# A second attention joined with its router and its experts in one block, the experts' products left in float32

## The chip, the cores and the metric

The kernel runs on one core of one Trainium2 chip. The core has five engines, each with its own instruction queue that it works through in order: TensorE (PE in the profile; PEld is its loading of weights), VectorE (DVE), ScalarE (ACT), GpSimd (POOL) and SyncE (SP), which here only issues transfers. Engines wait for each other through semaphores, and 16 DMA engines move the data. The metric is the device time of one execution in microseconds (us); the time before is the median of three runs.

## The reference

Four sublayers over x of shape 4 x 1024 x 256, each added to x, each on the layer norm of x: cross attention with 8 heads over a context of 77 rows, a feed-forward layer with the best 2 of 8 experts per batch, cross attention with 16 heads, and an expert-choice layer. The last two are what the change touches:

```python
scores = jnp.einsum('bqhd,bkhd->bhqk', q, k) * scale        # 16 heads, 77 keys
attn = jax.nn.softmax(scores, axis=-1)
out = jnp.einsum('bhqk,bkhd->bqhd', attn, v).reshape(B, Nq, h * dh)
return out @ Wo + bo
...
logits = jnp.einsum('bsd,de->bse', x, Wg) + bg              # 16 experts
probs = jax.nn.softmax(logits, axis=-2)                     # over the 1024 rows
vals, idx = jax.lax.top_k(jnp.transpose(probs, (0, 2, 1)), 64)
tok = x[bidx, idx]                                          # 64 rows per expert and batch
h = jax.nn.relu(jnp.einsum('bekd,edo->beko', tok, w1) + b1b)
h = jax.nn.relu(jnp.einsum('bekd,edo->beko', h, w2) + b2b)
h = jnp.einsum('bekd,edo->beko', h, w3) + b3b
outputs = jnp.zeros((B, S, O), x.dtype).at[bidx, idx].add(h * vals[..., None])
```

An expert takes its 64 best rows of each batch, so the router needs the logits of all 1024 rows of a batch before anything can be chosen.

## The kernel before

There are four phases, one after another, each closed by a barrier over all engines: `attention_phase` (a0), `ffn0_phase` (f0), `attention_phase` again (a1) and `expert_choice_phase` (f1). x stays in on-chip memory as 32 tiles of 128 rows, 8 per batch.

**Second attention.** Its 16 heads go in two groups of 8, so there are 8 passes (batch and group) of 8 tiles, 64 units. Keys and queries are folded into one matrix G per pass, values and output weights into one matrix V. Products are made in a fast float32 format in three parts: both operands are split into a high part and a rest, and high x high, rest x high and high x rest are summed. Unit u goes through the engines in steps s = u, u+1, ...; the program is written out by hand, and in each step each engine does in this order:
- PE: the transposed input of a later unit (`prep`, only in passes where the tile is new), `scores(s)` (12 products of 308 columns, L502), one piece of the next pass's G or V (`setup`, L280 to L293, in steps 0, 2, 4, 5 and 6 of a pass but not in the last), `probs_transpose(s-2)` (5 transposes, L512 and L514), `attend(s-3)` (15 products of 256 columns, L524).
- VectorE: statistics of a finished tile, `residual(s-4)` (L630), sum and reciprocal of unit s-1 (L617, L622), `score_max(s)` (L605), the rest of a `setup` piece, `score_sub(s)` (L612).
- ScalarE: copies of `prep` and `setup`, `normalise` (L355, the layer norm of a tile that `prep` will turn two steps later), `probT_copy(s-2)` (four copies, L563 and L566), `exp(s)` (L557).
- GpSimd: `normalise_probs(s-1)` (L699), `probT_lo(s-2)` (L705), which is what `attend` waits for, and after a batch `rstd` (L717), a power of -0.5.

`scores(u)` waits for `score_sub(u-2)`, so it may run before `exp(u-1)`.

**Router and experts.** After the barrier VectorE and GpSimd normalise all 32 tiles (L1425), SP sends them to memory as `xn_rows` in four transfers of 1 MB and x to the output in another four, PE turns each tile (L1537) and ScalarE copies it; `logits(b)` (L1472) follows a batch. VectorE takes the logits over (L1654) and picks the 64 best of each half in 8 rounds (L1658 to L1664); halves are merged through PE (L1478) and a dozen short VectorE instructions (L1670 to L1709), which give the row numbers (`rows`, L1687). GpSimd then gathers the rows of 6 experts (L1730, two indirect transfers per expert), and for each expert waits for its result and adds it into the output (L1738, two indirect transfers that add), each behind the same half of the expert before, then gathers for the sixth expert on. PE turns an expert's rows (L1485) and makes three layers (L1506 and L1513, L1506 and L1513, L1528), the products again in three parts: the weights are split by ScalarE (`w_hi`, L1566) and by GpSimd (`w_lo` of the first four, L1747) or VectorE (the others, L1627), the inputs and hidden values by ScalarE (L1571 to L1578) and VectorE (L1632, L1636). `weigh` (L1644) scales the result.

Of the kernel before, what the change touches and what calls it, by code (L numbers as in the profile page):

```python
# [21 lines left out]
P = 128  # L22
# [5 lines left out]
DH = 64  # L28
# [19 lines left out]
class Program:  # L48


    def __init__(self, nc, ctx):
# [20 lines left out]
        self.const_in, self.bias_in = self.sem("f1_const_in"), self.sem("f1_bias_in")  # L72
# [23 lines left out]
    def load_choice_constants(self, sp, wg_in, bg_in, first_row_in, b1_in, b2_in, b3_in):  # L96

        sp.dma_start(self.wg[:], wg_in.rearrange("(c p) e -> p c e", p=P)).then_inc(self.const_in, 16)
        sp.dma_start(self.bg[:], bg_in).then_inc(self.const_in, 16)
        sp.dma_start(self.first_row[:], first_row_in).then_inc(self.const_in, 16)  # L100
        for n, bi in enumerate((b1_in, b2_in, b3_in)):
            sp.dma_start(self.bias[:, n, :], bi.to_broadcast([P, E1])).then_inc(self.bias_in, 16)
# [14 lines left out]
def attention_phase(pr, name, heads, kT, vT, bo_in, load=None, choice_constants=None):  # L117
# [29 lines left out]
    with ExitStack() as ctx:  # L147
# [47 lines left out]
        tail_zeroed, power_set, pad_zeroed = sem("tail_zeroed"), sem("power_set"), sem("pad_zeroed")  # L195
# [162 lines left out]
        with nc.Block() as block:  # L358
# [60 lines left out]
            def _(act):  # L419
# [10 lines left out]
                act.wait_ge(tail_zeroed, 1)  # L430
# [16 lines left out]
            def _(dve):  # L447
                dve.memset(en[:], 0.0).then_inc(pad_zeroed, 1)
# [13 lines left out]
            @block.gpsimd  # L462
            def _(pool):
                pool.memset(vtail[:], 0.0).then_inc(tail_zeroed, 1)
                pool.memset(power[:], -0.5).then_inc(power_set, 1)
                pool.wait_ge(power_set, 1)
# [857 lines left out]
def expert_choice_phase(pr, y_out, xn_dram, w1_in, w2_in, w3_in):  # L1324

    nc = pr.nc
    Q = B // 2
# [5 lines left out]
    TB = 4  # L1333
    ROUNDS = K1 // 8
    POOL_TILES = (2, 5, 7)
    with ExitStack() as ctx:
        def sb(nm, shape, dt=F32):
            return ctx.enter_context(nc.sbuf_tensor(f"f1.{nm}", shape, dt))

        def sem(nm):  # L1340
            return pr.sem(f"f1_{nm}")
# [6 lines left out]
        def raw(e):  # L1348
            return pr.stage[:, (e % 2) * WC:(e % 2) * WC + WC]

        rows = sb("rows", [P, Q, E1], U32)
        gatew = sb("gatew", [P, Q, E1])
        w_hi = sb("w_hi", [P, R, WC], F32R)
        w_lo = sb("w_lo", [P, R, WC], F32R)
        wg, bg, first_row, bias = pr.wg, pr.bg, pr.first_row, pr.bias
        const_in, bias_in = pr.const_in, pr.bias_in
        lg = sb("lg", [P, CHK])
        left = sb("left", [P, CHK])
        ex = sb("ex", [P, CHK])
        vals = sb("vals", [P, K1])  # L1360
        idx = sb("idx", [P, K1], U32)
        nmax = sb("nmax", [P, 1])
        tot = sb("tot", [P, 1])
        wide = sb("wide", [P, 4, P])
        pick = sb("pick", [P, HB])
        upper_s = sb("upper_s", [P, 4, HB])
        diff = sb("diff", [P, HB])
        diff_picked = sb("diff_picked", [P, HB])
        best = sb("best", [P, HB])
        nmax_all = sb("nmax_all", [P, HB])  # L1370
        e_arg = sb("e_arg", [P, 3, HB])
        e_val = sb("e_val", [P, 3, HB])
        z_half = sb("z_half", [P, 2, HB])
        z = sb("z", [P, HB])
        rz = sb("rz", [P, HB])
        yo = sb("yo", [P, R, Q, D])


        with ExitStack() as early:
            xn = early.enter_context(nc.sbuf_tensor("f1.xn", [P, B * NT, D], F32))  # L1380
            xT = early.enter_context(nc.sbuf_tensor("f1.xT", [P, 2, KD, S], F32))
        a_his = sb("a_hi", [P, 3, 2, KD * GT], F32R)
        a_los = sb("a_lo", [P, 3, 2, KD * GT], F32R)
        act_fs = sb("act_f", [P, 2, 2, KD * GT])
        xg = sb("xg", [P, XR, Q, D])

        def a_hi(n, e):
            return a_his[:, n, e % 2, :]

        def a_lo(n, e):  # L1390
            return a_los[:, n, e % 2, :]

        def act_f(n, e):
            return act_fs[:, n, e % 2, :]

        xn_dve, xn_pool, xn_sent = sem("xn_dve"), sem("xn_pool"), sem("xn_sent")
        tr_done, xT_copied, logits_done = sem("tr_done"), sem("xT_copied"), sem("logits_done")
        raw_in = [sem("raw_in0"), sem("raw_in1")]
        w_hi_done, w_lo_pool, w_lo_dve = sem("w_hi_done"), sem("w_lo_pool"), sem("w_lo_dve")
        step, vals_done, nmax_done, exp_done = sem("step"), sem("vals_done"), sem("nmax_done"), sem("exp_done")  # L1400


        wide_act, wide_idx, wide_turned = sem("wide_act"), sem("wide_idx"), sem("wide_turned")
        args_done, choice_made = sem("args_done"), sem("choice_made")
        x_written = sem("x_written")
        xg_in = [sem(f"xg_in{s}") for s in range(XR)]
        in_T, in_hi, in_lo = sem("in_T"), sem("in_hi"), sem("in_lo")
        h_done, relu_done, h_hi, h_lo = ([sem(f"{nm}{n}") for n in range(2)]
                                         for nm in ("h_done", "relu_done", "h_hi", "h_lo"))
        y_done, y_ready = sem("y_done"), sem("y_ready")  # L1410
        added = [sem(f"added{q}") for q in range(Q)]

        lg_bank = pr.bank[0]
        t_bank = [pr.bank[2], pr.bank[3], pr.bank[4], pr.bank[5]]
# [3 lines left out]
        y_bank = [pr.bank[6], pr.bank[7]]  # L1418
        block = ctx.enter_context(nc.Block())

        def by_pool(i):
            return i % NT in POOL_TILES

        def normalise(engine, i, done):
            engine.tensor_scalar(xn[:, i, :], pr.x[:, i, :], pr.mean[:, i:i + 1], pr.rstd[:, i:i + 1],  # L1425
                                 ALU.subtract, ALU.mult).then_inc(done, 1)

        def wait_xn(engine, i):

            engine.wait_ge(xn_dve, sum(not by_pool(v) for v in range(i + 1)))  # L1430
            reach(engine, xn_pool, sum(by_pool(v) for v in range(i + 1)))

        def wait_weights(engine, e):

            if e < R:
                engine.wait_ge(w_lo_pool, e + 1)
            else:
                engine.wait_ge(w_lo_dve, e - R + 1)

        @block.sync  # L1440
        def _(sp):
            def load_weights(e):
                if e >= 2:
                    wait_weights(sp, e - 2)
                for n, w in enumerate((w1_in, w2_in, w3_in)):
                    sp.dma_start(raw(e)[:, bass.ts(n, KD * D)].rearrange("p (c o) -> p c o", c=KD),
                                 w[e].rearrange("(c p) o -> p c o", p=P)).then_inc(raw_in[e % 2], 16)

            for e in range(2):
                load_weights(e)  # L1450
            for b in range(B):
                wait_xn(sp, (b + 1) * NT - 1)
                sp.dma_start(xn_dram[b * S:(b + 1) * S, :].rearrange("(t p) d -> p t d", p=P),
                             xn[:, b * NT:(b + 1) * NT, :]).then_inc(xn_sent, 16)
            for b in range(B):
                sp.dma_start(y_out[b].rearrange("(t p) d -> p t d", p=P),
                             pr.x[:, b * NT:(b + 1) * NT, :]).then_inc(x_written, 16)
            for e in range(2, E1):
                load_weights(e)
            sp.wait_ge(bias_in, 48)  # L1460
            for s in range(2):
                sp.wait_ge(raw_in[s], 48 * E1 // 2)

        @block.tensor
        def _(pe):
            def logits(b):
                pe.wait_ge(xT_copied, (b + 1) * NT)
                cols = slice(0, 2 * E1) if b % 2 else slice(E1, 3 * E1)
                for kd in range(KD):
                    for half in range(NCK):  # L1470
                        rows0 = HB * half + 2 * E1 * (b // 2)
                        mm = pe.matmul(lg_bank[rows0:rows0 + 2 * E1, :], wg[:, kd, cols],  # L1472
                                       xT[:, b % 2, kd, bass.ts(half, CHK)], start=(b % 2 == 0 and kd == 0),
                                       stop=(b % 2 == 1 and kd == KD - 1), skip_group_check=True)
                mm.then_inc(logits_done, 1)
# [4 lines left out]
            def turn(e):  # L1480
                pe.wait_ge(xg_in[e % XR], (e // XR + 1) * 16 * Q)
                reach(pe, in_lo, e - 1)
                for kd in range(KD):
                    for q in range(Q):
                        mm = pe.transpose(in_bank[e % 2][:, kd * GT + q * P:kd * GT + q * P + P],  # L1485
                                          xg[:, e % XR, q, bass.ts(kd, P)], pr.ident[:])
                mm.then_inc(in_T, 1)

            def weights(e, n, kd, lo, hi):
                base = (n * KD + kd) * D  # L1490
                return w_hi[:, e % R, base + lo:base + hi], w_lo[:, e % R, base + lo:base + hi]

            def layer(e, n):
                hi_ready, lo_ready = (in_hi, in_lo) if n == 0 else (h_hi[0], h_lo[0])
                if n == 0:
                    wait_weights(pe, e)
                pe.wait_ge(hi_ready, e + 1)
# [348 lines left out]
```

## Time and profile before

| | us |
|---|---|
| median of 3 runs | 1123.03 (1121.16 to 1123.42) |
| the profiled execution, its own time | 1124.07 |
| its span, first to last instruction | 1122.3 |
| PE busy | 995.1 (89%) |
| VectorE busy | 753.5 (67%) |
| GpSimd busy | 545.2 (49%) |
| ScalarE busy | 528.2 (47%) |
| second attention, scores of unit 63 end | 927.76 |
| choice begins (L1654) | 963.64 |
| first gather (L1730) | 989.78 |
| last add (L1738) begins | 1112.65 |

All positions are in us from the start of the span. A share of busy time is an average over phases with different limits, so the stretches are read one by one: which engine has no gap, and which wait ends last. Ends of matmuls are modelled, so two of them can be shown overlapping; the distance between starts is their pace.

### The profile page before, as it was taken

What the parts mean: (1) busy time and instruction counts of PE and PEld (TensorE: products, weight loads), DVE (VectorE), ACT (ScalarE), POOL (GpSimd) and SP (SyncE); (2) the same over time, 40 slices, a digit from 0 to 9 for tenths busy, and PEclk for the clock granted to TensorE, in tenths of its full rate; (3) what the DMA queues carried; (4) which work ended last, traced back from release to release, by engine and by line L of the source; (5) the groups of instructions that cost most, each with busy time, mean ns of one, the idle gap of its engine ahead of it and who ended that gap; (6) DMA issues with size and microseconds to landing.
All of it is one profiled execution on the core that took longest, in us unless ns stands there. A gap on an engine that the chain in (4) does not pass through costs nothing. (4 is left out here: it accounts for less than half of the span.)

```text
span 1122.3 us, 19535 instructions
## 1 busy us (share of the span) xinstructions
PE 995.1 (89%) x7144; PEld 896.3 (80%) x7144; DVE 753.5 (67%) x1589; ACT 528.2 (47%) x1096; POOL 545.2 (49%) x572
## 2 busy tenths in 40 slices
PE   7899999559999999999999799999999997357783
PEld 5688999437899999999998599999999996157772
DVE  3388888585676676666744577777777776657652
ACT  3465665244333343333322555656656554346661
POOL 1167779692010011002000266776776777468885
PEclk9899999869999999999999799999999998768887
DMA  9000000040220201202200000000000003937764
GB/s 287 2 1 2 1 1 1 2 150 1 76 75 2 75 9 68 75 0 76 75 2 6 3 1 1 1 2 1 1 2 1 1 1 106 306 113 172 177 130 47
DMA packets 49446, 57.68 MB, mean 51 GB/s; under 512 B 5000, under 2 KB 45520, under 8 KB 49360
## 3 DMA queue, kind: packets, MB, share of 16 engines
q1 hardware_dynamic: 43216, 48.15, 13.6%
q0 software_dynamic: 6144, 8.39, 4.5%
q8 instruction: 53, 0.87, 0.3%
q14 instruction: 33, 0.27, 0.1%
HBM read 43.95 MB, written 12.58 MB: 50 GB/s over the span
## 5 line engine op out<-in xcount | busy, mean ns | idle before, releaser
L1058 ACT ACTIVATE f0.hid<-banks,f0.b 128x512 f32<-128x512 f32 x128 | 88.3, 690 | 229.2 <-PE banks L935 226.1
L952 PE MATMUL banks<-f0.w_hi,f0.h_hi 128*128 128x256 f32 x512 | 145.8, 285 | 0.0
L952 PE MATMUL banks<-f0.w_hi,f0.h_lo 128*128 128x256 f32 x512 | 142.5, 278 | 0.0
L952 PE MATMUL banks<-f0.w_lo,f0.h_hi 128*128 128x256 f32 x512 | 142.2, 278 | 0.0
L92 POOL TENSOR_TENSOR wait_carry<-one 128x1 f32<-128x1 f32 x35 | 7.8, 223 | 269.8 <-DVE f0.xn L1124 148.3
L1143 DVE CAST f0.h_hi<-f0.hid 128x512 fp32r<-128x512 f32 x128 | 56.0, 437 | 122.0 <-ACT f0.hid L1058 121.7
L705 POOL TENSOR_TENSOR a1.pT_lo<-a1.pT,a1.pT_hi 128x640 fp32r<-128x640 f32 x64 | 100.4, 1569 | 73.9 <-ACT a1.pT L566 73.9
L935 PE MATMUL banks<-f0.xT_hi,f0.w_hi 128*128 128x512 f32 x256 | 101.2, 395 | 8.5 <-DVE f0.w_lo L1137 8.5
L935 PE MATMUL banks<-f0.xT_hi,f0.w_lo 128*128 128x512 f32 x256 | 101.8, 398 | 0.0
L935 PE MATMUL banks<-f0.xT_lo,f0.w_hi 128*128 128x512 f32 x256 | 101.4, 396 | 0.0
L952 PEld LDWEIGHTS banks<-f0.w_hi,f0.h_hi 128*128 128x128 f32 x512 | 96.3, 188 | 5.3 <-issue 1.1
L952 PEld LDWEIGHTS banks<-f0.w_hi,f0.h_lo 128*128 128x128 f32 x512 | 96.7, 189 | 3.9
L699 POOL TENSOR_TENSOR a1.en<-a1.ex,a1.rc 128x512 f32<-128x512 f32 (+1 forms) x128 | 88.3, 710 | 21.2 <-DVE a1.rc L622 17.8
L524 PE MATMUL banks<-a1.v_hi,a1.pT_hi 128*128 128x256 f32 x320 | 94.9, 297 | 1.9 <-POOL a1.pT_lo L705 1.9
L952 PEld LDWEIGHTS banks<-f0.w_lo,f0.h_hi 128*128 128x128 f32 x512 | 96.3, 188 | 0.0
L1145 DVE TENSOR_TENSOR f0.h_lo<-f0.hid,f0.h_hi 128x512 fp32r<-128x512 f32 x128 | 90.3, 705 | 4.4
L524 PE MATMUL banks<-a1.v_lo,a1.pT_hi 128*128 128x256 f32 x320 | 89.4, 279 | 0.0
L524 PE MATMUL banks<-a1.v_hi,a1.pT_lo 128*128 128x256 f32 x320 | 89.3, 279 | 0.0
L502 PE MATMUL banks<-a1.g_hi,a1.xT_hi 128*128 128x308 f32 x256 | 82.0, 320 | 0.0
L502 PE MATMUL banks<-a1.g_hi,a1.xT_lo 128*128 128x308 f32 x256 | 79.0, 308 | 0.0
L502 PE MATMUL banks<-a1.g_lo,a1.xT_hi 128*128 128x308 f32 x256 | 78.7, 307 | 0.0
L1738 POOL DMA_INDIRECT out<-f1.yo,f1.rows x32 | 57.9, 1809 | 19.9 <-issue 7.3
(254 smaller groups left out, 3067.7 us busy)
## 6 DMA issues: line engine op xcount, KB each, us to landing
stage<-f_w SPq DMA_DIRECT2D x16, 1024.0 KB, 6.3
stage<-f_w SPq DMA_DIRECT2D x48, 256.0 KB, 3.9
x_res<-x_in SPq DMA_DIRECT2D x4, 1024.0 KB, 11.2
xn_rows<-f1.xn SPq DMA_DIRECT2D x4, 1024.0 KB, 4.9
out<-x_res SPq DMA_DIRECT2D x4, 1024.0 KB, 10.1
stage<-a_wqT SPq DMA_DIRECT2D x1, 1024.0 KB, 5.7
stage<-a_wo SPq DMA_DIRECT2D x1, 1024.0 KB, 8.1
a0.w_next<-a_wk SPq DMA_DIRECT2D x1, 768.0 KB, 8.0
```

Source lines behind the costliest of these rows:

```text
L92: ins = engine.tensor_tensor(spare, self.one[:], self.one[:], ALU.mult)
L502: mm = pe.matmul(score_bank[u % 2][:, half, :], xt[:, kd, bass.ts(t, P)], gm[:, p, kd, bass.ts(half, HALF)], start=(i == 0), stop=(i == 3 ...
L524: mm = pe.matmul(av_bank[:, 0:D], pt[:, u % 2, bass.ts(c, P)], vm[:, p, c, :], start=(i == 0), stop=(i == 3 * NCH - 1))
L699: ins = pool.tensor_tensor(part.rearrange("p (h j) -> p h j", j=width)[:, :, 0:hi - lo], e3[:, :, lo:hi], rc[:, u % 2, :].unsqueeze(2).to_ ...
L705: pool.tensor_tensor(pT_lo[:, u % 2, :], pT[:, u % 2, :], pT_hi[:, u % 2, :].bitcast(F32), ALU.subtract).then_inc(pT_lo_done, 1)
L935: mm = pe.matmul(h_bank[i % 2][:], w1_of(wt, j, kd, f), xt[:, kd, bass.ts(c, CHK)], start=(n == 0), stop=(n == 3 * KD - 1))
L952: mm = pe.matmul(y_of(i, t), ht[:, i % RING, bass.ts(t, P)], w2_of(wt, j, f), start=(f == 0 and n == 0 and t % 2 == 0), stop=(f == FT - 1 ...
L1058: act.activation(hid[:, i % 2, :], h_bank[i % 2][:], ACT.Gelu, bias=b1[:, j, f:f + 1]).then_inc(gelu_done, 1)
L1143: dve.tensor_copy(h_hi[:, i % RING, :], hid[:, i % 2, :]).then_inc(h_hi_done, 1)
L1145: dve.tensor_tensor(h_lo[:, i % RING, :], hid[:, i % 2, :], h_hi[:, i % RING, :].bitcast(F32), ALU.subtract).then_inc(h_lo_done, 1)
L1738: pool.indirect_dma_start(y_out.rearrange("b s d -> (b s) d"), bass.IndirectOffsetOnAxis(ap=rows[:, q, e:e + 1], axis=0), yo[:, e % R, q, ...
```

## The change

`attention_phase` for layer 1 and `expert_choice_phase` become one function, `attention_and_choice`, with one block; the first attention keeps `attention_phase`. Attention memory that the experts reuse is guarded by a wait for the last `attend`.

- Batches 0 to 2 are normalised, turned and routed beside later passes: `normalise_row` on ScalarE at the end of a step, `turn_tile` on PE at the start of the next, by the list TURN_STEPS. The logits of batches 0 and 1 are made in step 59, those of batch 2 in step 65.
- Tiles of batch 3 are finished one at a time in steps 60 to 70: statistics on VectorE, the power on GpSimd, the row on VectorE, turn and logits on PE.
- Normalised tiles lie in a ring of four (`rn`) and are sent one by one (32 transfers instead of 4); x goes to the output batch by batch.
- The experts' weights are loaded into a ring of four and used as they are, and inputs and hidden values are not split: one float32 product in place of three, ScalarE alone copies and applies relu; VectorE keeps only `weigh`.
- Some semaphores are merged (`const_in`, `pool_set`).

```diff
+    TURN_STEPS = ((28, 29, 38, 39, 40, 41, 42, 43), (44, 45, 54, 55, 56, 56, 57, 57), (60, 60, 61, 61, 62, 62, 63, 63))
+    LOGITS_STEP, LAST_LOGITS_STEP = 59, UNITS + 1
+    LAG_TURN, LAG_ROUTE = 6, 7
...
+        def wait_slot(engine, i):
+            if i >= RN:
+                engine.wait_ge(turn_written, turn_number[i - RN] + 1)
+                engine.wait_ge(rn_sent[i % RN], 16 * (i // RN))
...
+            def tile_out(i):
+                if i < (B - 1) * NT:
+                    sp.wait_ge(rn_act, i + 1)
+                else:
+                    sp.wait_ge(rn_dve, i - (B - 1) * NT + 1)
+                sp.dma_start(xn_dram[i * P:i * P + P, :], rn[:, i % RN, :]).then_inc(rn_sent[i % RN], 16)
+            def load_weights(e):
+                reach(sp, y_done, e - R + 1)
+                for n, w_ap in enumerate((w1_in, w2_in, w3_in)):
+                    sp.dma_start(w[:, e % R, bass.ts(n, KD * D)]...).then_inc(w_in[e % R], 16)
+            for i in turn_order:
+                if i % NT == 0 and i < (B - 1) * NT:
+                    rows_out(i // NT)
+                tile_out(i)
+            rows_out(B - 1)
+            sp.wait_ge(av_done, UNITS)
+            for e in range(E1):
+                load_weights(e)
...
+            def turn_tile(n, use, banks, before):
+                i = use[1]
+                if i < (B - 1) * NT:
+                    pe.wait_ge(rn_act, i + 1)
+                else:
+                    pe.wait_ge(rn_dve, i - (B - 1) * NT + 1)
+                reach(pe, misc_free, before[0])
+                reach(pe, turn_copied, before[1])
+                for kd in range(KD):
+                    mm = pe.transpose(pr.bank[banks[0]][:, bass.ts(kd, P)], rn[:, i % RN, bass.ts(kd, P)], pr.ident[:])
+                mm.then_inc(turn_written, 1)
...
+                    if "prep" in uses[s][0]:
+                        misc(*uses[s][0]["prep"])
+                    for use in uses[s][0]["turns"]:
+                        turn_tile(*use)
+                    scores(s)
+                    if "setup" in uses[s][0]:
+                        misc(*uses[s][0]["setup"])
+                    if "logits" in uses[s][0]:
+                        first_logits(*uses[s][0]["logits"])
...
             def layer(e, n):
-                for m in range(KD):
-                    for kd in range(KD):
-                        wh, wl = weights(e, n, kd, m * P, m * P + P)
-                        for w in (wh, wl):
-                            pe.matmul(dst[:, bass.ts(m, GT)], w, ah[:, bass.ts(kd, GT)], start=first, stop=False,
-                                      skip_group_check=True)
-                            first = False
-                pe.wait_ge(lo_ready, e + 1)
...
+                        mm = pe.matmul(dst[:, bass.ts(m, GT)], weights(e, n, kd, m * P, m * P + P),
+                                       act_in(n, e)[:, bass.ts(kd, GT)], start=(kd == 0), stop=(kd == KD - 1))
...
+            def normalise_row(i):
+                if i % NT == 0:
+                    act.wait_ge(late_shift, i // NT + 1)
+                wait_slot(act, i)
+                act.activation(rn[:, i % RN, :], pr.x[:, i, :], ACT.Identity, scale=pr.rstd[:, i:i + 1],
+                               bias=pr.shift[:, i:i + 1]).then_inc(rn_act, 1)
...
+                if LAG_T <= s < UNITS + LAG_T:
+                    probT_copy(s - LAG_T)
+                if s < UNITS:
+                    exp(s)
+                    if "logits" in uses[s][0]:
+                        logits_copy(*uses[s][0]["logits"])
+                if "last" in uses[s][0]:
+                    turn_copy(*uses[s][0]["last"])
+                for i in turns_after(s):
+                    normalise_row(i)
...
+            def last_stats(u):
+                t = u - LAST
+                dve.wait_ge(res_done, u + 1)
+                then(dve.bn_stats(stats[:, t, :], pr.x[:, (B - 1) * NT + t, :]))
+                then(dve.bn_aggr(last_mv[:, t, :], stats[:, t, :]))
+                dve.tensor_scalar(last_var[:, t:t + 1], last_mv[:, t, 1:2], EPS, None, ALU.add).then_inc(last_ve, 1)
+            def last_normalise(u):
+                t = u - LAST
+                i = (B - 1) * NT + t
+                dve.wait_ge(last_rstd, t + 1)
+                wait_slot(dve, i)
+                dve.tensor_scalar(rn[:, i % RN, :], pr.x[:, i, :], last_mv[:, t, 0:1], pr.rstd[:, i:i + 1],
+                                  ALU.subtract, ALU.mult).then_inc(rn_dve, 1)
...
+                    score_sub(s)
+                if LAST <= s - LAG_RES < UNITS:
+                    last_stats(s - LAG_RES)
+                if LAST <= s - LAG_RES - 1 < UNITS:
+                    last_normalise(s - LAG_RES - 1)
...
+                if LAST <= s - LAG_RES < UNITS:
+                    last_power(s - LAG_RES)
+            for k in range(RN):
+                pool.wait_ge(rn_sent[k], 16 * len(range(k, B * NT, RN)))
             pool.wait_ge(choice_made, 2)
```

`turns_after(s)` are the tiles that step s+1 turns. LAST is 56, the first unit of the last pass; `last` is the turn of a batch 3 tile, behind `attend` in step u+6.

## Rows read from the trace of the kernel before

**Rows 1.** Stages: length, busy us of PE, PEld, DVE, ACT, POOL, clock, DMA
```profile
680.00:930.00 250.00, 250.00 (x2072) 235.12 (x2070) 192.49 (x378) 149.28 (x357) 178.38 (x188) 1.00 0.01 1
...
930.00:940.00 10.00, 7.44 (x57) 6.52 (x56) 4.00 (x14) 3.39 (x9) 5.99 (x5) 1.00 0.00 0
```

**Rows 2.** Timeline of step 63: start, duration, engine, line, output and inputs
```profile
926.07 0.30 PE L502 MATMUL banks<-a1.g_hi,a1.xT_hi 128*128 128x308 f32 x1
...
927.76 0.27 PE L512 MATMUL banks<-ident,a1.en 128*128 128x128 f32 x1
...
929.79 0.74 ACT L557 ACTIVATE a1.ex<-a1.ex 128x616 f32<-128x616 f32 x1
...
930.08 0.30 PE L512 MATMUL banks<-ident,a1.en 128*128 128x128 f32 x1
```

**Rows 3.** Chain that ended last, from 943 us on: start, duration, what
```profile
950.08 1.84 PE banks L1472 x8
...
963.64 0.76 DVE f1.lg L1654
...
981.58 3.46 DVE f1.wide L1670
...
986.32 2.10 DVE f1.diff_picked L1680
```

**Rows 4.** Timeline of POOL through choice and experts
```profile
981.52 6.81 POOL L1747 TENSOR_TENSOR f1.w_lo<-stage,f1.w_hi 128x1536 fp32r<-128x1536 f32 x2 [10.08 <-ACT f1.w_hi L1566]
989.78 1.24 POOL L1730 DMA_INDIRECT f1.xg<-xn_rows,f1.rows  x1 [1.46 <-DVE f1.rows L1687]
...
1010.95 2.46 POOL L1738 DMA_INDIRECT out<-f1.yo,f1.rows  x1 [6.16 <-DVE f1.yo L1644]
...
1036.46 3.00 POOL L1738 DMA_INDIRECT out<-f1.yo,f1.rows  x1 [0.30 <-issue]
...
1087.67 1.62 POOL L1738 DMA_INDIRECT out<-f1.yo,f1.rows  x1 [0.30 <-issue]
...
1112.65 1.55 POOL L1738 DMA_INDIRECT out<-f1.yo,f1.rows  x1 [0.30 <-issue]
```

**Rows 5.** Timeline of steps that prepare V (768, 770) and G (794, 797)
```profile
768.73 0.59 ACT L355 ACTIVATE a1.xn<-x_res,shift,rstd 128x256 f32<-128x256 f32 x1
...
770.08 1.08 PE L289 MATMUL banks<-stage,vT 64*64 64x256 f32 x8
...
794.26 1.12 PE L280 MATMUL banks<-kT,stage 64*128 64x77 f32 x16
...
797.67 0.27 PE L478 MATMUL banks<-ident,a1.xn 128*128 128x128 f32 x1
797.69 0.72 ACT L557 ACTIVATE a1.ex<-a1.ex 128x616 f32<-128x616 f32 x1
```

**Rows 6.** Weight loads of 256 KB each, 990 to 1122 us
```profile
DMA to landing us min/median/max: 2.6/3.8/6.0
```

**Rows 7.** Timeline of PE among the experts, with its idle time before
```profile
1037.15 0.33 PE L1485 MATMUL banks<-ident,f1.xg 128*128 128x128 f32 x1 [2.51 <-DMA f1.xg<-xn_rows,f1.rows]
```

**Rows 8.** A stage two us later, columns as in rows 1
```profile
1039.00:1040.00 1.00, 1.00 (x6) 1.00 (x6) 0.16 (x1) 0.17 (x1) 0.69 (x2) 0.50 0.80 195
```

**Rows 9.** Timeline of POOL and PE in the drain of the second attention
```profile
935.73 1.55 POOL L705 TENSOR_TENSOR a1.pT_lo<-a1.pT,a1.pT_hi 128x640 fp32r<-128x640 f32 x1 [1.14 <-ACT a1.pT L566]
...
939.08 0.28 PE L524 MATMUL banks<-a1.v_lo,a1.pT_hi 128*128 128x256 f32 x1
...
941.89 1.64 POOL L717 TENSOR_TENSOR rstd<-a1.ve,a1.power 128x8 f32<-128x8 f32 x1 [4.62 <-DVE a1.ve L654]
```

**Rows 10.** Timeline of DVE among the experts
```profile
1036.25 1.76 DVE L1627 TENSOR_TENSOR f1.w_lo<-stage,f1.w_hi 128x1536 fp32r<-128x1536 f32 x1
```

**Rows 11.** Timeline of PE: unsplit float32 products, two records each, at full clock
```profile
17.64 8.20 PE L389 MATMUL banks<-a0.ctxT,a0.w_next 96*128 96x308 f32 x31
```

**Rows 12.** Adds into the output, 1000 to 1122 us
```profile
DMA to landing us min/median/max: 3.7/4.0/7.6
```

More of the change, by code:

```diff
@@ L1410, in expert_choice_phase @@
[L1410 to L1414, printed above, removed]
+        layer = HEADS.index(heads)
+        wqT, wo = pr.query_weights(layer)
+        bo = sb("bo", [P, D])
+        vtail = sb("vtail", [P, GP, TAILS])
+        g_hi = sb("g_hi", [P, 2, KD, GW], F32R)
+        g_lo = sb("g_lo", [P, 2, KD, GW], F32R)
+        v_hi = sb("v_hi", [P, 2, NCH, D], F32R)
@@ L1418, in expert_choice_phase @@
         y_bank = [pr.bank[6], pr.bank[7]]
-        block = ctx.enter_context(nc.Block())
[L1421 to L1431, printed above, removed]
@@ new lines, in attention_and_choice, with numbered @@
+        V_USES = [range(0, 2), range(2, 4), range(4, 5)]
+        SETUP = KD + len(V_USES)
+        MISC = (6, 7)
+        SETUP_STEPS = (0, 2, 4, 5, 6)
+        FIRST = [(("setup", 0, 0), (4, 5)), (("setup", 0, 1), (6, 7)), (("setup", 0, 2), (0,)), (("setup", 0, 3), (1,)),
+                 (("setup", 0, 4), (4,)), (("prep", 0), (3,)), (("prep", 1), (2,))]
+        assert len(FIRST) == SETUP + AHEAD
+        last_of, at, turned = {}, 0, 0
+        def numbered(use, banks):
+            nonlocal at, turned
+            alone = use[0] in ("turn", "logits")
+            before = [max([0] + [last_of[k][1] for k in banks if k in last_of and last_of[k][0] == kind])
+                      for kind in (False, True)]
+            if alone:
+                turned += 1
+            else:
+                at += 1
+            for k in banks:
+                last_of[k] = (alone, turned if alone else at)
+            return (turned if alone else at) - 1, use, banks, before
@@ new lines, in attention_and_choice, with turn_use @@
+        FIRST_USES = [numbered(use, banks) for use, banks in FIRST]
+        uses, turn_number = [], {}
+        def turn_use(i, bank):
+            use = numbered(("turn", i), (bank,))
+            turn_number[i] = use[0]
+            return use
+        for s in range(STEPS):
+            now = {}
+            if s < UNITS and prep_due(s + AHEAD):
+                now["prep"] = numbered(("prep", s + AHEAD), MISC[1:])
+            tiles = [b * NT + t for b in range(B - 1) for t in range(NT) if TURN_STEPS[b][t] == s]
+            now["turns"] = [turn_use(i, MISC[k]) for k, i in enumerate(tiles)]
+            if s % NT in SETUP_STEPS and s // NT + 1 < PASSES:
+                j = SETUP_STEPS.index(s % NT)
+                now["setup"] = numbered(("setup", s // NT + 1, j), MISC if j < KD else MISC[:1])
+            if s == LOGITS_STEP:
+                now["logits"] = numbered(("logits",), MISC[1:])
+            if LAST <= s - LAG_TURN < UNITS:
+                i = (B - 1) * NT + s - LAG_TURN - LAST
+                now["last"] = turn_use(i, MISC[i % 2])
+            uses.append((now, at))
@@ L1469, in logits @@
                 for kd in range(KD):
-                    for half in range(NCK):
-                        rows0 = HB * half + 2 * E1 * (b // 2)
[L1472 to L1475, printed above, removed]
+                    mm = pe.transpose(bank[:, bass.ts(kd, P)], xn[:, u % 2, bass.ts(kd, P)], pr.ident[:])
```

734 lines of the change are left out of this document (545 added, 189 removed).

## The prediction

> **What bounds the kernel now.** First the busy time by stretch: from 680 to 930 us, inside the second attention, TensorE is busy 250.0 of 250 us at full clock, VectorE 192, ScalarE 149, GpSimd 178 [rows 1]. There any microsecond that PE loses or gains in a step lengthens or shortens the kernel, and nothing else does. Then one step of that attention in order of time (step 63, the last with scores): PE runs the scores from 926.07 to 927.76, transposes and attend until 930.08, and goes on at once [rows 2]. A step is 4.0 us of PE, about 1.2 more where it also prepares the next pass. Then the chain that ended last, for the rest: row normalising, transposes and logits until VectorE takes the logits over at 963.64, the choice on VectorE alone until 988.9, and the experts, whose chain runs along GpSimd's gathers and adds to the end [rows 3, 4].
>
> So the change takes a stretch in which little overlaps (927.76 to 963.64) and puts most of it into a stretch in which PE has no gap. The question is what it costs there.
>
> **1. The row turns: +25.5 us.** For batches 0 to 2, ScalarE normalises a row tile at the end of step s, behind exp(s), and PE turns it at the start of step s+1, ahead of scores(s+1). PE works in order, so scores(s+1) now waits for exp(s) and for the normalising; before it waited for neither.
> - Plain step: scores end at 927.76 (call it E). exp starts at 929.79, E+2.03, and takes 0.74; the next ScalarE instruction starts some 0.1 before that end is shown, E+2.67 [rows 2]. The same form of normalising (xn, L355) takes 0.59 [rows 5]: E+3.26, with the semaphore E+3.32. PE was free at 930.08, E+2.3: 1.0 of waiting. Two transposes come on top: five of them and 15 products fill 927.76 to 930.08, 0.1 each: 0.2. A plain turn costs 1.2.
> - Behind a step that prepares G: scores end at 794.2, exp starts at 797.69, E+3.5; normalised at E+4.75, while PE was free at 797.67, E+3.45 [rows 5]: 1.3 and 0.2, 1.5.
> - Behind one that prepares V the normalising would stand where L355 stands at 768.73, done at 769.32; the following scores, 1.69 long, ended at 770.08, so PE was free at 768.39 [rows 5]: 1.0 and 0.2, 1.2.
> - Two turns in a step: a second normalising (0.52 behind the first) and its transposes: 1.75.
>
> By the step list: singles behind plain steps 28, 40, 42, 44 (4 x 1.2 = 4.8), behind V 29, 38, 39, 45, 54, 55 (6 x 1.2 = 7.2), behind G 41, 43 (2 x 1.5 = 3.0), doubles 56, 57, 60 to 63 (6 x 1.75 = 10.5). Nothing gives it back, since PE has no gap later in which to catch up.
>
> **2. The first logits, step 59: +4.9.** Eight 512-column products take 1.84 per batch [rows 3], 3.7 for two. Behind them transposes, ScalarE's copies and exp(59) come late (E+5.75), then two copies of the logits (0.6 each), then the two row tiles; scores(60) start at E+8.9 against E+2.3, 6.6, of which 1.75 is counted above.
>
> **3. VectorE in step 61: +2.0.** Its row 24 goes into the ring slot of tile 20, which is turned only in step 62 and whose transfer must have landed. Sent at about E+3.4 and landing some 2.8 later (weights of twice the size: 2.6 to 6.0 [rows 6]), it lets VectorE go on at E+6.2; behind that wait stand the row itself (0.45), the residual (0.35), the sum and reciprocal (0.95), so max(62) starts at E+7.95 instead of E+6.0. Bounds 1 and 5.
>
> **4. Last turns +0.7, clock +3.5.** The turns of tiles 24 and 25 follow attend in steps 62 and 63 and delay the row tiles once. Waits of 1 us leave the clock alone: from 930 to 940 PE is busy 7.4 of 10 us and the granted clock stays at 1.00 [rows 1]. But after a gap of 2.5 us it fell to 0.50 for some 3.5 us [rows 7, 8], which loses 1.75; points 2 and 3 each make a gap of that size. Bounds 0 and 3.5. Sum added: 36.6.
>
> **5. The tail: -16.4.** Before, E to the logits' takeover is 35.9. After: attend(63) ended at 939.2, E+11.4. GpSimd's last pT_lo began at 935.73 after 1.14 idle [rows 9]; two powers now stand ahead of it. No row has one of 128x1: between nothing and the 1.64 of the 128x8 power [rows 9]. I take 1.64, the same operation: 3.3 - 1.1 = +2.1; the third batch's logits add 0.5 more than the gap they fall into. So E+14.0. Then, for the last tile alone: residual 0.6, statistics 0.9, power 1.7, row 0.5, transposes 0.4, copy 0.5, logits 0.9: E+19.5. With the power at nothing it would be some 3 less.
>
> **6. The choice: -5.1.** Two short VectorE instructions lasted 3.46 and 2.10 [rows 3], each ending as one of GpSimd's w_lo pair (981.52, 6.81 us for two) ended [rows 4]. Those are gone; the like take 0.28 and 0.2.
>
> **7. The experts: -9.4.** GpSimd's order stays: two adds, two gathers per expert. An add takes 1.55 to 1.62 alone, but 3.00 at 1036.46, beside VectorE's w_lo at 1036.25 [rows 4, 10]. With no two-input SBUF work left on VectorE I take 1.6 and 1.0 and the 0.3 between: 6.4 per expert, against (1087.67 - 1010.95)/10 = 7.7. PE: an unsplit product is two records of 264 ns for 308 columns [rows 11], 0.44 us for 256; twelve and the transposes make 5.7 per expert, under 6.4. Start: 10 us of products with the first 3.5 us at half clock, against the split ones' shorter time: first add 22.5 after the first gather instead of 21.2. Then 64, some 1.5 of waiting for earlier adds (landing 3.7 to 7.6 [rows 12]), five of 4.6 as at the end now, 0.6 for PE, 1.9 for the second add: 113.5 against 1112.65 - 989.78 = 122.9.
>
> The trace shows the two engines holding each other up [rows 4, 10]. The Trainium skill, "GPSIMD Engine Reference", Specifications, says that GpSimd shares its SBUF interfaces with VectorE's instructions that have two SBUF inputs or run in a two-port mode; the trace agrees (3.00 against 1.6). By that rule the new rows on VectorE in steps 61 to 68 could meet GpSimd's work too, one instruction of 1.55 at worst on the path, 1131 in all.
>
> **At nothing:** the merged semaphores (loads landed hundreds of us earlier); 28 more transfers on SP at some 0.5 us of issue, spread over 35 steps, where only point 3 waits; the 12 weight loads behind the last 1 MB of x, which have about 30 us until the first layer and would add up to 10 if that cover were gone; block barriers, under 0.4.
>
> Sum: 36.6 - 16.4 - 5.1 - 9.4 = +5.7. The profiled execution took 1124.07, 1.0 over the median of the runs shown: 1129.8, or about **1129** as a median.
>
> **Rivals.**
> - **PE has room in its steps (faster).** 12 x 308, 5 x 128 and 15 x 256 columns at 2.4 GHz are 3.41 us of the 4.00: if products that have waited run closer together, each of the 18 turn steps gives back 0.59, 10.6 us, and the time is 1118. It decides below 1.0 us per turn step on average, where the total reaches the old time less 0.2%. Against it: the products start 0.14 and 0.12 apart wherever PE is unhindered, and weight loads fill 235 of 250 us [rows 1]. The Trainium skill, "Perfetto Trace Analysis", Identifying the Most-Contended Engine, calls matmul busy time a bad measure for this reason and asks for the weight loads; these, at 94%, leave it little room. 0.17.
> - **Weights come too late.** They are asked for when expert e-4 is done and needed one expert later, about 6 us; three issues and a landing of 2.6 to 6.0 [rows 6] make 4.5 to 7.3. At 7.4 per expert the gain of point 7 is gone: 1139. 0.13.
> - **The clock falls in the last pass.** If the waits of 1 to 1.6 us suffice, PE's 4 us become 8 in steps 56 to 63, some 2.5 net each: 1150. The row of 930 to 940 speaks against it [rows 1]. 0.08.
> - **GpSimd's instructions stay slow** beside other traffic, so that unsplitting does not do what it should: point 7 is nothing, 1139. 0.07.
>
> **Numbers.** The forecast has 0.55, by its bounds 1124 to 1135. The range of 1118 to 1140 leaves out the clock rival and the far edge of the first. Under 0.2% a measurement of this kernel tells nothing (the three runs lie 0.2% apart). Faster: the first rival and a little of the forecast's edge, 0.18; within 0.2%: 0.15; slower 0.67.
>
> **What would show it.** After: max to max 5.2 and 5.7 us where steps 28, 29, 38 to 45 and 54 to 63 had 4.0 and 5.2; PE waiting there for ScalarE's row tile (wrong if it does not); scores(63) some 36 us later than now; takeover of the logits 19 to 20 us behind it; no VectorE instruction of the choice over 1 us; adds at 1.6 us, 6.4 per expert. A period of 7 or more with PE waiting for weights would make the second rival right; 4.0 in the turn steps the first.

## The result, and the profile after

The changed kernel takes 1128.81 us (median of 15 runs, 1126.03 to 1131.61) against 1123.87 us for the kernel before in 15 runs beside it (1117.63 to 1128.48): a ratio of 1.0043, with a 95% interval of 1.0025 to 1.0060. It is slower by some 5 us where 5.7 were forecast. Its profiled execution took 1127.2 us with a span of 1125.2.

The busy time of the engines, as the page gives it (PE was 89%, VectorE 67%, GpSimd 49%, ScalarE 47%):

```profile
PE 1008.5 (90%) x6976; PEld 895.3 (80%) x6976; DVE 694.4 (62%) x1526; ACT 503.1 (45%) x1075; POOL 506.7 (45%) x563
```

VectorE, GpSimd and ScalarE have less to do and the kernel is longer: the near balance hides four large terms. The marks are starts of instructions that both traces have: the maximum of a unit's scores on VectorE (L605, now L2064), the logits' takeover (L1654, now L2180), GpSimd's first gather and its first, eleventh expert's first and last add.

| stretch, us | before | after | difference | forecast |
|---|---|---|---|---|
| maximum of unit 6 to that of unit 63 | 266.73 | 299.73 | +33.0 | +36.6 |
| to the takeover of the logits | 35.68 | 19.57 | -16.1 | -16.4 |
| to the first gather | 26.14 | 21.11 | -5.0 | -5.1 |
| to the last add | 122.87 | 112.54 | -10.3 | -9.4 |
| to the end of the span | 9.65 | 9.44 | -0.2 | no term |

That makes +1.3. The other 1.6 of the two spans' difference lies ahead of unit 6, where the change left the instructions as they were: the first attention's first copy on ScalarE (L316) starts at 18.04 us before and at 18.72 after, its first exp (L557) at 55.76 and 57.55, and in the nine profiled executions of changed kernels in this study that copy starts at 18.12 to 20.93. The last stretches vary too: to the last add it takes 112.0 to 114.3 us in those nine, whose experts are programmed alike. One execution of the kernel before doesn't show whether that spread is its own too, so below kernels are compared stretch by stretch, with the medians beside them. The medians lie nearly 2 us further apart than the two profiled executions; no trace shows where those are.

**The row turns.** The waits of the stretch from 600 to 965 us (engine, line, releaser: us in total, times, longest) have a new entry:

```profile
PE banks L1779 <- ACT f1.rn L1946: 18.2, 18, 2.2
```

PE waits for ScalarE's row tile in front of the turns of every one of the 18 steps that have them. The chain that ended last (start, us, what) runs through both engines there; first a single turn, then two in a step:

```profile
904.59 0.60 issue
905.19 0.59 ACT f1.rn L1946
905.83 0.44 PE banks L1779 x2
906.27 1.72 PE banks L1812 x12
...
915.53 0.21 ACT a1.pT L1974
915.88 0.74 ACT a1.ex L1965
916.62 0.98 ACT f1.rn L1946 x2
917.65 0.44 PE banks L1779 x2
918.09 1.71 PE banks L1812 x12
```

The reader is to see what the plain step of before [rows 2] did not have: PE's turn stands behind ScalarE's copies, exp and row, and the scores (L1812) stand behind the turn. The line called "issue" at 904.59 is ScalarE's exp, which ran from 904.57.

**Steps 60 and 62**, same chain:

```profile
933.56 3.56 PE banks L1790 x16
...
939.28 0.60 ACT a1.ex L1965
939.88 0.53 ACT f1.lg L1960
940.42 0.68 ACT f1.lg L1960
941.12 1.10 ACT f1.rn L1946 x2
942.27 0.44 PE banks L1779 x2
...
952.80 0.50 ACT f1.rn L1946
953.31 1.69 DMA xn_rows<-f1.rn
955.13 0.41 DVE f1.rn L2119
```

Behind the 3.56 us of first logits (L1790) come, on ScalarE, exp, two copies of logits and two rows. In step 62 (between the maxima of units 61 and 62) VectorE's row waits for the transfer that frees its place in the ring.

**The tail**, same chain; attend is L1834, the last batch's logits L1790:

```profile
964.88 1.42 DVE f1.rn L2119
...
972.64 1.84 PE banks L1790 x8
...
974.86 1.75 PE banks L1834 x15
...
976.83 1.86 PE banks L1790 x16
...
980.54 0.37 PE banks L1779 x2
980.90 1.11 PE banks L1790 x8
982.11 0.77 DVE f1.lg L2180
```

The 1.42 is VectorE's row of tile 26. From 972.64 on PE's own order sets the end: the third batch's logits, the last attend, then logits and turns (0.37 each) tile by tile without a gap.

**The choice** (timeline of VectorE: start, us) has the two instructions that took 3.46 and 2.10 [rows 3] at 0.60 for a pair and 0.23; **the experts** (timeline of GpSimd, with its idle time before) have every add at 1.55 to 1.63:

```profile
999.74 0.60 DVE L2197 TENSOR_SCALAR f1.wide<-f1.idx,choice_first_row 64x128 f32<-64x128 uint32 x2
1001.62 0.23 DVE L2207 TENSOR_TENSOR f1.diff_picked<-f1.diff,f1.pick 128x64 f32<-128x64 f32 x1
```

```profile
1003.22 1.19 POOL L2279 DMA_INDIRECT f1.xT<-xn_rows,f1.rows  x1 [24.51 <-DVE f1.rows L2214]
...
1025.35 1.63 POOL L2287 DMA_INDIRECT out<-f1.yo,f1.rows  x1 [7.15 <-DVE f1.yo L2173]
...
1089.68 1.62 POOL L2287 DMA_INDIRECT out<-f1.yo,f1.rows  x1 [0.30 <-issue]
...
1115.76 1.55 POOL L2287 DMA_INDIRECT out<-f1.yo,f1.rows  x1 [0.30 <-issue]
```

From 1025.35 to 1089.68 ten experts took 64.33, 6.43 each, where it was 7.67 [rows 4].

### The profile page after: what moved, and what is told of

Its sections match the earlier page's. It is cut to its first block and busy times, and to the rows that moved or that the text cites. A ratio compares the mean times of both kernels' runs of the same rounds, so it can differ in the third digit from the quotient of the medians.

```text
span 1125.2 us, 19135 instructions
## 1 busy us (share of the span) xinstructions
PE 1008.5 (90%) x6976; PEld 895.3 (80%) x6976; DVE 694.4 (62%) x1526; ACT 503.1 (45%) x1075; POOL 506.7 (45%) x563
## 5 line engine op out<-in xcount | busy, mean ns | idle before, releaser
L2250 POOL TENSOR_TENSOR a1.en<-a1.ex,a1.rc 128x512 f32<-128x512 f32 (+1 forms) x128 | 88.5, 713 | 27.1 <-DVE a1.rc L2081 24.7
L1834 PE MATMUL banks<-a1.v_hi,a1.pT_hi 128*128 128x256 f32 x320 | 94.8, 296 | 1.9 <-DVE x_res L2089 1.2
L1834 PE MATMUL banks<-a1.v_lo,a1.pT_hi 128*128 128x256 f32 x320 | 89.4, 279 | 0.0
L1834 PE MATMUL banks<-a1.v_hi,a1.pT_lo 128*128 128x256 f32 x320 | 89.3, 279 | 0.0
L1812 PE MATMUL banks<-a1.g_hi,a1.xT_hi 128*128 128x308 f32 x256 | 84.1, 328 | 0.0
L1812 PE MATMUL banks<-a1.g_hi,a1.xT_lo 128*128 128x308 f32 x256 | 79.3, 310 | 0.0
L1812 PE MATMUL banks<-a1.g_lo,a1.xT_hi 128*128 128x308 f32 x256 | 79.0, 309 | 0.0
L2064 DVE TENSOR_REDUCE a1.mx<-banks 128x8 f32<-128x616 f32 x64 | 50.3, 787 | 38.1 <-PE banks L1812 37.8
```

The source lines that it names most:

```text
L1812: mm = pe.matmul(score_bank[u % 2][:, half, :], xt[:, kd, bass.ts(t, P)], gm[:, p, kd, bass.ts(half, HALF)], start=(i == 0), stop=(i == 3 ...
L1834: mm = pe.matmul(av_bank[:, 0:D], pt[:, u % 2, bass.ts(c, P)], vm[:, p, c, :], start=(i == 0), stop=(i == 3 * NCH - 1))
L2064: dve.tensor_reduce(mx[:, u % 2, :].rearrange("p (a h) -> p a h", a=2), by_head(score_bank[u % 2]), AX_X, ALU.max).then_inc(max_done, 1)
L2250: ins = pool.tensor_tensor(part.rearrange("p (h j) -> p h j", j=width)[:, :, 0:hi - lo], e3[:, :, lo:hi], rc[:, u % 2, :].unsqueeze(2).to_ ...
```

## The experiments

In all of them a turn's cost is read as the distance between the maxima of two units, less that distance in the kernel before. "Singles" are the twelve turns of steps 28 to 55; outside the steps with turns and logits (and, for the second column, the steps right after them) no step from unit 7 on differs by more than 0.05.

| us added | after | turn_behind_scores | rows_early | early_logits_58 | early_ring_8 |
|---|---|---|---|---|---|
| singles | 16.5 | 7.4 | 2.7 | 2.7 | 2.7 |
| 56 and 57 (58) | 3.6 | 0.9 | 0.9 | 0.9 | 0.9 |
| 59 | 0 | 0 | 0 | 3.72 | 3.73 |
| 60 | 6.85 | 3.71 | 5.80 | 0.45 | 0.45 |
| 61 | 1.79 | 1.45 | 0.46 | 0.45 | 1.22 |
| 62 | 2.51 | 2.94 | 0.97 | 0.96 | -0.13 |
| 63 | 1.82 | 0.43 | 1.12 | 1.14 | 1.23 |
| together | 33.0 | 16.8 | 11.9 | 10.3 | 10.1 |
| tail | 19.57 | 19.26 | 19.56 | 19.59 | 18.54 |
| maximum of unit 6 to the end (before 461.07) | 462.39 | 447.72 | 441.81 | 439.72 | 438.00 |

**Is it ScalarE's order, or PE's own added work?** Two kernels change nothing but an order.

```diff
                 if "setup" in uses[s][0]:
                     misc(*uses[s][0]["setup"])
+            for i in turns_after(s):
+                normalise_row(i)
             if LAG_T <= s < UNITS + LAG_T:
                 probT_copy(s - LAG_T)
...
-            for i in turns_after(s):
-                normalise_row(i)
```

> ScalarE normalises the row tiles of step s+1 ahead of the probability copies and exp(s) instead of behind them; nothing else moves. Theory (the price of a turn step is PE's wait for exp(s) and the row behind it): the row is ready before PE is free, the 18 waits of PE for the row tile (18.2 us in the changed kernel) go, a single turn step keeps only its transposes (0.2 to 0.45 over the old step instead of 1.3 to 1.55), a double 0.4 to 0.9 instead of 1.8; step 60 still waits for the logits' copies. Some 16 to 19 us off the changed kernel: 1109 to 1113. Rival (the steps are full, and the added work on ScalarE and PE is itself the price): the row pushes the copies and exp back by its 0.5 to 0.6, the turn steps keep at least half of their extra, 1118 or more.

It took 1106.41 us, 0.982 of the kernel before on the same chip (0.980 to 0.984), 3 us less than the 1109 to 1113 expected. A single turn now costs 0.18 to 0.24, a double one 0.45. In the chain PE follows itself without a gap (the same double turn as above, of rows_early):

```profile
904.01 0.44 PE banks L1779 x4
904.45 1.70 PE banks L1812 x12
906.15 0.11 PE banks L1822
906.26 0.44 PE banks L1824 x4
906.70 1.75 PE banks L1834 x15
```

So of the 33.0 us, 21.1 were waiting for an instruction that could have been done earlier, and a turn's own price on PE is its transposes, 0.11 each. The other order moves PE instead of ScalarE:

```diff
+                    scores(s)
                     for use in uses[s][0]["turns"]:
                         turn_tile(*use)
-                    scores(s)
```

> PE turns the row tiles behind scores(s) instead of ahead of them; ScalarE's order stays as in the changed kernel. Theory (PE's wait for exp and row): by the time the scores are over the row has long been ready, so the waits for row tiles go and a turn costs its transposes alone, 0.2 to 0.45 each; 16 to 19 us off the changed kernel, 1109 to 1113, the same as with the rows early, although ScalarE does nothing earlier. Rival (the added work is the price): no gain beyond 5 us, 1123 or more. If this one gains and the one with the rows early does not, ScalarE is what is full.

1107.76 us, 0.984 (0.982 to 0.986). The wait for row tiles is gone here too, but for 0.5 us. The singles cost 4.7 more than in rows_early, 4.1 of it since ScalarE's copy of a turned tile comes late and the next piece of G or V on PE waits for its bank (waits of the same stretch):

```profile
PE banks L1614 <- ACT f1.xT L1952: 1.9, 4, 0.5
PE banks L1618 <- ACT f1.xT L1952: 1.1, 2, 0.6
PE banks L1605 <- ACT f1.xT L1952: 1.1, 2, 0.6
```

**Do the halves add up?** The kernel before with the experts' half of the change alone: one ring of float32 weights, no high and low parts, no splitting on ScalarE, VectorE and GpSimd.

```diff
-                        for w in (wh, wl):
-                            pe.matmul(dst[:, bass.ts(m, GT)], w, ah[:, bass.ts(kd, GT)], start=first, stop=False,
...
+                        mm = pe.matmul(dst[:, bass.ts(m, GT)], weights(e, n, kd, m * P, m * P + P),
+                                       act_in(n, e)[:, bass.ts(kd, GT)], start=(kd == 0), stop=(kd == KD - 1))
```

> The kernel before with the experts' half of the change alone: float32 weights in a ring of four, no splitting, attention and router as they were. Theory (the parts add up): the choice shortens by 5 us, as GpSimd's weight subtractions no longer hold VectorE up, and the experts from 122.9 to about 112.5 between first gather and last add: 15 us under the kernel before, 1107 to 1110, adds at 1.6 us. Rival (the experts gain only together with the joined phases, for instance because weights and x then arrive earlier): under 8 us, 1115 or more.

1111.05 us, 0.986 (0.982 to 0.989), where 1107 to 1110 were expected. The passes keep their 266.7, the tail its 35.69, the choice takes 21.09 and the experts 113.68: 5.05 and 9.2 less than before, and nothing elsewhere. So this half is the whole of the gain behind the logits, and the half that joins the blocks costs 33.0 and gains 16.1.

**The tail.** In the last pass VectorE's row goes behind the next step's sum and reciprocal:

```diff
                     exp_rec(s - 1)
+                if LAST <= s - LAG_RES - 2 < UNITS:
+                    last_normalise(s - LAG_RES - 2)
...
-                if LAST <= s - LAG_RES - 1 < UNITS:
-                    last_normalise(s - LAG_RES - 1)
```

> In the last batch VectorE writes the row of unit u one step later, behind the sum and the reciprocal, instead of at the end of the step. Theory (the row at 964.9 takes 1.42 instead of 0.41 since GpSimd's pT_lo runs beside it, and sum and reciprocal of unit 63 wait behind it): the stretch from max(63) to the takeover of the logits shrinks from 19.6 by 0.9 to 1.3. Rival (the drain is set by GpSimd's and PE's own order): unchanged within 0.3.

The tail fell from 19.57 to 18.50, the rest of the attention's added time is 32.6; one execution took 1128.18 us. The row at 964.88 was on the path, for one us. Whether its 1.42 was its own price is asked of the row by itself:

```diff
-                pool.tensor_tensor(pT_lo[:, u % 2, :], pT[:, u % 2, :], pT_hi[:, u % 2, :].bitcast(F32),
-                                   ALU.subtract).then_inc(pT_lo_done, 1)
+                if u < LAST:
+                    pool.tensor_tensor(pT_lo[:, u % 2, :], pT[:, u % 2, :], pT_hi[:, u % 2, :].bitcast(F32),
+                                       ALU.subtract).then_inc(pT_lo_done, 1)
+                else:
+                    pool.memset(pT_lo[:, u % 2, :].bitcast(F32), 0.0).then_inc(pT_lo_done, 1)
```

> Leaves out the low half of the probabilities for the last pass (steps 56 to 63): there GpSimd fills that tile with zeros instead of subtracting, an instruction without SBUF inputs, at the same place in its queue. Everything else is the changed kernel. Theory: VectorE's row at 964.88, which took 1.42 us instead of 0.41 while GpSimd's subtraction of two SBUF inputs ran from 964.60 to 966.15, takes 0.41 to 0.5, since the two engines no longer hold each other up; the 1.42 was not the row's own price. The tail of 19.57 becomes 18.5 if that row was late by itself, as moving it gave 18.50 in row_behind_sum. Rival 1: the row takes 1.42 again, because something else than GpSimd's two inputs slows it (its own output buffer, whose former reader has just finished, or the transfer beside it); tail 19.5. Rival 2: the row takes 0.41 and the tail stays at 19 or more, because PE's order sets it.

The row and what GpSimd did beside it, first in the changed kernel, then here (timelines of DVE and POOL):

```profile
964.60 1.55 POOL L2256 TENSOR_TENSOR a1.pT_lo<-a1.pT,a1.pT_hi 128x640 fp32r<-128x640 f32 x1 [1.95 <-ACT a1.pT L1974]
964.88 1.42 DVE L2119 TENSOR_SCALAR f1.rn<-x_res,f1.last_mv,rstd 128x256 f32<-128x256 f32 x1
```

```profile
963.66 0.63 POOL L2260 MEMSET a1.pT_lo<- 128x640 f32 x1 [2.42 <-ACT a1.pT L1974]
963.96 0.48 DVE L2119 TENSOR_SCALAR f1.rn<-x_res,f1.last_mv,rstd 128x256 f32<-128x256 f32 x1
```

0.48 instead of 1.42: beside the subtraction VectorE's row lasts until GpSimd is done, beside a fill it does not. The first rival falls here; the second falls by row_behind_sum, where GpSimd's work stayed as it was. The tail became 17.71, 0.8 less than expected: the fill is also 0.92 shorter than the subtraction, and attend waits for it, so the tail's gain isn't the row's alone.

**The ring.**

```diff
-    RN = 4
+    RN = 8
```

> The changed kernel with one size changed: the ring of row tiles has 8 places instead of 4, so that row 24 takes the place of tile 16, which has long been turned and sent, not of tile 20, whose transfer lands in step 62. Theory: the 2.53 us for which VectorE waits in step 62 for that transfer are gone, and the step has only the 1.79 of a double turn in place of 2.51; step 60, the tail from the last maximum (19.57) and the experts stay, so 33.0 becomes 32.3 and the span 1124.5. Rival: VectorE's wait stood beside PE's own wait for ScalarE's row tiles and was no part of the 2.51, which then stays.

Step 62 fell to 1.79, as the theory had it, and step 63 rose from 1.82 to 2.12, so only 0.4 is left; the one execution took 1129.33 us. VectorE's row, no longer held back by 2.5 us, now lasts as long as GpSimd's subtraction, but that isn't what lengthens step 63: VectorE then waits 1.11 us for PE's scores (timeline of DVE), and row_behind_sum, where the same row takes 0.41, has the same 1.80 and 2.12.

```profile
959.74 1.40 DVE L2119 TENSOR_SCALAR f1.rn<-x_res,f1.last_mv,rstd 128x256 f32<-128x256 f32 x1
...
963.52 0.80 DVE L2064 TENSOR_REDUCE a1.mx<-banks 128x8 f32<-128x616 f32 x1 [1.11 <-PE banks L1812]
```

On the path is ScalarE (timeline of ACT):

```profile
959.24 0.74 ACT L1965 ACTIVATE a1.ex<-a1.ex 128x616 f32<-128x616 f32 x1
959.93 0.38 ACT L1952 ACTIVATE f1.xT<-banks 128x256 f32<-128x256 f32 x1
960.21 1.08 ACT L1946 ACTIVATE f1.rn<-x_res,shift,rstd 128x256 f32<-128x256 f32 x2
```

Between exp and the two rows stands the copy of tile 24's turn (L1952): the rows start 0.97 behind the start of exp, and 0.61 in the step before (953.46 and 954.07), where no such copy stands. So the ring cost 0.4, and the turn of tile 24 cost 0.33 (2.12 less 1.79); in the changed kernel step 63 hid this, since the maximum of unit 62, from which it is counted, was late already. No run moves the copy.

**Can more be had?** rows_early with the first logits one step earlier:

```diff
-    LOGITS_STEP, LAST_LOGITS_STEP = 59, UNITS + 1
+    LOGITS_STEP, LAST_LOGITS_STEP = 58, UNITS + 1
```

> The row tiles are normalised ahead of the step's copy and exp, as in rows_early, and the first two batches' logits stand behind step 58 instead of 59, so that they no longer fall into the step whose successor also waits for two row tiles that ScalarE makes behind the copies of the logits. Theory: in step 60 it is ScalarE's queue (two copies of logits, then exp, then the sum) that PE waits for, on top of the 3.7 us of products. In step 58 no row tile is due for the step after (none is turned in 58 or 59), so step 59 costs the 3.7 of products and less than 1 besides, step 60 no more than another double turn (0.45): max(0) to max(63) grows by 10.5 to 11 instead of 11.9 over the kernel before, and the time is 1105 to 1106. Rival: the products and copies cost the same 5.8 wherever they stand, since what is late is the next step's transposes behind the copies: 1106.4 plus 0.4 for step 60, which then has its double turn alone.

1104.33 us, 0.982 (0.980 to 0.985). Step 59 pays 3.72, the products' 3.56 and little else, and step 60 its 0.45. Together that is 1.6 less than the 5.80 of rows_early: nearly all that the first logits cost there on top of their products and the double turn was ScalarE's queue. And that with the ring of 8 and VectorE's row moved. The expectation speaks of the next step's sum, as in row_behind_sum; the edit puts the row behind the sum of its own step, ahead of the maximum, earlier than in the changed kernel and not later:

```diff
-    RN = 4
+    RN = 8
...
+                if LAST <= s - LAG_RES - 1 < UNITS:
+                    last_normalise(s - LAG_RES - 1)
                 if s < UNITS:
                     score_max(s)
...
-                if LAST <= s - LAG_RES - 1 < UNITS:
-                    last_normalise(s - LAG_RES - 1)
```

> As early_logits_58, and two more edits: the ring of row tiles has 8 places instead of 4, so that VectorE's first row of the last batch waits for the transfer of a tile sent four tiles earlier, and in the last pass VectorE writes its row behind the next step's sum and reciprocal instead of ahead of them. Theory: step 62 loses its extra (0.97 in rows_early) down to the 0.45 of a double turn, the tail from the last maximum to the taking over of the logits becomes 18.5 instead of 19.56 as in row_behind_sum, and the time is 1.5 to 2 us under early_logits_58: 1103 to 1104. Rival: PE sets the drain by its own order and the ring's wait was hidden already under ScalarE's row tiles, so the time stays within 0.5 us of early_logits_58.

1103.77 us, 0.983 (0.980 to 0.986); by their medians these three kernels can't be told apart. The tail fell to 18.54, the number expected, but by another way: the row of tile 26, which had stood in the tail, now stands ahead of the maximum of unit 63. Steps 61 to 63 hardly gained: 2.3 together against 2.55 in early_logits_58, where turns alone would take 1.35. The row that was moved now waits for GpSimd's power and then runs beside its multiplication (L2250, from 932.09 to 933.51), and the maximum of unit 61 stands behind it:

```profile
931.46 0.20 DVE L2081 RECIPROCAL a1.rc<-a1.sm 128x8 f32<-128x8 f32 x1
932.15 1.13 DVE L2119 TENSOR_SCALAR f1.rn<-x_res,f1.last_mv,rstd 128x256 f32<-128x256 f32 x1 [0.49 <-POOL rstd L2274]
933.21 0.79 DVE L2064 TENSOR_REDUCE a1.mx<-banks 128x8 f32<-128x616 f32 x1
```

So the theory failed on the passes, and on the tail this edit does not test it. All three are 19 to 20 us under the kernel before on their own chip.

## Why the prediction was right

The sign and the mechanism held: PE had no room, and every turn step shows its wait. That the size came out too is in part luck: the stretches add up to +1.3 in the traces where +5.7 was forecast, with errors of 3.6 and 0.9 us in single terms, and the medians' +4.9 contain time that lies ahead of the change or that no trace shows. By its points:

1. **Row turns, +25.5:** 16.5 for singles (15.0 forecast) and 10.7 for six doubles at 1.79 (10.5), 27.2. A single cost 0.1 more than forecast on average; its two transposes cost the 0.2 forecast, as rows_early shows.
2. **First logits, +4.9:** 6.85 less 1.79 makes 5.1. early_logits_58 shows how it divides: 3.6 of products, the rest ScalarE's queue.
3. **VectorE's wait for the ring, +2.0:** mis-sized; with the ring of 8 it proves to be 0.4. The mechanism was there, but the transfer took 1.69, where 2.8 was taken from loads of twice the size [rows 6], and part of what step 62 lost would have been lost to point 4 in step 63.
4. **Last turns +0.7, clock +3.5:** the step that failed. The last turns delay the row tiles once, as forecast, but by 0.33, and the clock didn't fall. PE stood still from 939.57 to 941.78, and in the windows around it (columns as in [rows 1]) the granted clock is 1.00:

```profile
939.00:940.00 1.00, 0.56 (x5) 0.36 (x4) 0.40 (x2) 1.00 (x3) 0.65 (x1) 1.00 0.00 0
940.00:941.00 1.00, 0.00 (x0) 0.00 (x0) 0.93 (x3) 0.99 (x2) 0.89 (x1) 1.00 0.00 0
941.00:942.00 1.00, 0.22 (x2) 0.20 (x2) 0.00 (x0) 0.97 (x3) 0.96 (x1) 1.00 0.00 0
942.00:943.00 1.00, 0.95 (x8) 0.73 (x7) 0.00 (x0) 0.86 (x3) 0.42 (x2) 1.00 0.37 126
```

   The forecast took the gap of 2.51 among the experts, after which the clock was at 0.50 [rows 7, 8], as the price of any gap near that length. That the gap here was 0.3 shorter doesn't explain it: in the first attention of the same trace PE stood still for only 2.00 us, from 98.73 to 100.73, and the clock fell:

```profile
99.00:100.00 1.00, 0.00 (x0) 0.00 (x0) 1.00 (x5) 0.00 (x0) 0.89 (x2) 1.00 0.00 0
...
102.00:103.00 1.00, 1.00 (x6) 1.00 (x6) 0.65 (x2) 0.60 (x1) 1.00 (x2) 0.50 0.00 0
```

   What kept the clock at step 60 stays open. The stretch came out 3.6 below its forecast: 3.9 by this point and 1.6 by the one before, against 1.9 more in the first two.
5. **The tail, -16.4:** -16.1, by errors that cancel, so this number is luck. The powers of 128x1 took 0.54 to 0.69, not 1.64 [rows 9]; but VectorE's row took 1.42 instead of 0.41 ahead of the drain, the third batch's logits stood in front of the last attend with all of their 1.84 where 0.5 was allowed, and at the end a cheap power gains nothing: PE is busy with the turns and logits of earlier tiles, and the last row, done at 979.15, is turned only at 980.54. The forecast left PE's own queue out of the last five us.
6. **The choice, -5.1:** -5.0, by the two instructions named.
7. **The experts, -9.4:** -10.3, and -9.2 in unsplit_alone; the pace of 6.4 per expert and the start of 22.5 (22.13) held. GpSimd's adds stayed at 1.6 once VectorE had no two-input work beside them.

The profiled execution was taken as 1.0 over the median; in 15 runs the median of before was 1123.87, and the sum of +2.9 in the traces stands beside +4.9 in the medians, within the interval's 2.8 to 6.7.

**The rivals.** *PE has room:* refuted; outside its turns no step gives anything back, and in rows_early a turn costs exactly its transposes. *Weights too late:* in front of the 256 records of the experts' first two layers (L1894) PE waited 0.3 us in all for weights. *The clock falls in the last pass:* 1.00 in every us from 922 to 982. *GpSimd stays slow:* 1.55 to 1.63 in every add. The sentence on VectorE's new rows meeting GpSimd's work, drawn from the Trainium skill ("GPSIMD Engine Reference", Specifications: the two share SBUF interfaces), described what happened: 1.42 against 0.41 in the changed kernel, and 0.48 in no_low_half, where GpSimd's instruction has no SBUF input. Which of the two cases that the page names the row falls under, two SBUF inputs or a two-port mode, no run here shows. It was worth the one us that row_behind_sum gives back, where at most 1.55 had been allowed.

## What to carry to other kernels

Where one engine has no gap, an instruction put into its queue costs its own time plus all that its producer is late; the producer has to be done a step earlier, and here moving one call on another engine ahead of two others was worth 21 us, four times what the whole change had lost. Read such a change as a loop: which engine now waits for which, and whether that one has just begun its own step's work. And before a wait is removed, look for what comes second: VectorE waited 2.5 us for its ring, but without that wait PE's and ScalarE's own order set the pace only 0.4 us earlier.

## What had not been expected of the hardware

VectorE's row of 128x256, subtracting and multiplying by two values per partition, has one wide input and took 0.41 us alone, yet 1.40 to 1.42 beside GpSimd's subtraction: it ended some 0.15 us after it each time. GpSimd's power of one column took a third (0.55) of the power of eight (1.64). And TensorE kept its full clock over a gap of 2.21 us in step 60, though a gap of 2.00 us earlier in the same trace was followed by 0.50.
